# The product of running state and chunk decay, moved from VectorE to GpSimd in a Mamba block

## The chip, the core and the metric

The kernel runs on one NeuronCore of a Trainium2 chip. A core has four compute engines with an instruction stream each: TensorE (PE; it loads weights, PEld, beside its matmuls), VectorE (DVE), ScalarE (ACT) and GpSimd (POOL). A fifth stream, SyncE (SP), issues the transfers. Each stream is worked off in order; the streams meet only at semaphores: an instruction adds to one when it is done, another waits until it has reached a value. Matmuls write to PSUM, eight banks of 128 x 512 f32; GpSimd works in SBUF alone.

The metric is the device time of one execution in microseconds, lower is better.

## The reference

The layer norm of x (2 batches, 512 tokens, 256 columns) feeds two branches, whose results are added to x: a Mamba block with a chunked scan, and a feed-forward block with weights rounded to fp8. The change concerns the scan over chunks:

```python
def step(prev, inp):
    st, dec = inp
    new = prev * jnp.exp(dec)[:, :, None, None] + st
    return (new, prev)
init = jnp.zeros((b, h, p, n), x.dtype)
_, prev_states = jax.lax.scan(step, init, (jnp.moveaxis(states, 1, 0), jnp.moveaxis(dA_chunk, 1, 0)))
...
y_inter = jnp.einsum('bcln,bclh,bchpn->bclhp', Cc, jnp.exp(dA_cs), prev_states)
y = (y_intra + y_inter).reshape(b, s, h, p)
```

A state has 32 heads of 16 rows and 128 columns; the decay has one number per head and chunk.

## The kernel before

The kernel takes chunks of LC = 64 tokens, so each batch has NC = 8 chunks and NT = 4 tiles of 128 tokens; tile n (0 to 7) holds the chunks 2n and 2n + 1. The order on every engine is written out by hand. After the projections, the convolution and the first half of the feed-forward work (up to about 100 us) the last loop runs over the eight tiles, on all engines at once, and the second half of the feed-forward steps (`gate_up`, `fuse_up`, `fuse_low`, `down`) is spread among the tiles.

The state lies in SBUF as 128 (state columns) x 512 (32 heads x 16), in three buffers taken in turn, `state[:, c % 3]`. In tile n:

- TensorE's `chunk_states` (L597) makes the contribution of each chunk from `xw` (GpSimd's product of x, time step and decay, `decayed_x`, L385) into the banks of "s".
- VectorE's `gated` (L1189) takes the finished y of the tile before; then `next_state` is called for the chunks 2n and 2n + 1 (in the last tile of a batch for 2n alone). The first chunk of a batch copies its contribution (L1116). Every other takes the state before times its decay (L1119) and, after waiting for its own product, adds the contribution from PSUM (L1123). That makes 12 products and 12 sums.
- VectorE goes on with `fuse_up`, two `mix_tile`, `x_times_dt` (makes `xdt`), two more `mix_tile`, `scale_inter` and `result`.
- TensorE goes on, after `chunk_states`, with `segments`, `gate_up` and `turn_tokens`, then `out_projection(n - 1)` (L648), and later `from_states` (L609), which reads the states, and `within_chunks`.
- GpSimd does `sum_squares(n - 1)`, two `fuse_low`, `decayed_x(n + 1)`, `reciprocal_rms(n - 1)` and, in three tiles, a pair of `add_ffn`.

The banks are shared by a table, BANKS. Bank 5 holds in turn "s" of chunk 2n + 1 and "out" of tile n - 1. So `out_projection(n - 1)` must wait until VectorE's sum has read "s" 2n + 1, that is for `state_ready`; only chunks 7 and 15, the last of each batch, have no "s" and no such wait. The names of L1119 and L1123 in a trace are `state<-state,decay_all` and `state<-state,bank`.

`xn`, the normalised x (128 x 4 x 256), is read for the last time when TensorE turns the second batch, at about 37 us.

Of the kernel before, what the change touches and what calls it, by code (L numbers as in the profile page):

```python
# [6 lines left out]
ALU = mybir.AluOpType  # L7
# [6 lines left out]
P = 128  # L14
LC = 64
NS = 128
HP = 16
# [53 lines left out]
def mamba_and_ffn_block(nc, x, w_bcdt, w_x, w_z, params, w_out_t, seg_s, seg_l, gate_w, up_w, down_w, down_scale, out):  # L71
    NB, S, DIM = x.shape
    HID = w_z.shape[2]
    H = w_bcdt.shape[2] - 2 * NS
# [3 lines left out]
    NT = S // P  # L78
    NN = NB * NT
    NC = S // LC  # L80
# [12 lines left out]
    with ExitStack() as ctx:  # L93
        def sb(name, shape, dt=F32):
            return ctx.enter_context(nc.sbuf_tensor(name, shape, dt))

        def sem(name):
            return ctx.enter_context(nc.semaphore(name))
# [30 lines left out]
        rstd = sb("rstd", [P, NT])  # L129
        shift = sb("shift", [P, NT])  # L130
        xn = sb("xn", [P, NT, DIM])
        xn_hi = sb("xn_hi", [P, NB, KT, S], F32R)
        xn_lo = sb("xn_lo", [P, NB, KT, S], F32R)
        xbc = sb("xbc", [P, NB, NV, S])
# [13 lines left out]
        decay_all = sb("decay_all", [P, NB, NC, H])  # L148
# [6 lines left out]
        state = sb("state", [P, 3, HID])  # L155
# [51 lines left out]
        cs_high, cs_rest_ready, cs_mid, cs_split, cs_stored, decays_ready = (  # L207
            sem(n) for n in ("cs_high", "cs_rest_ready", "cs_mid", "cs_split", "cs_stored", "decays_ready"))
# [6 lines left out]
        state_scaled, state_ready, inter_done, inter_zero, inter_ready = (  # L215
            sem(n) for n in ("state_scaled", "state_ready", "inter_done", "inter_zero", "inter_ready"))
# [10 lines left out]
        def wait_filled(eng, name, n=0):  # L227

            k, _, fills = JOB[name, n]
            eng.wait_ge(full[k], fills)  # L230
            return bank[k]
# [4 lines left out]
        def states_before(c):  # L236

            return c - c // NC

        def wait_states_made(eng, n):  # L240

            c = 2 * n + 1 if (2 * n + 1) % NC != NC - 1 else 2 * n
            eng.wait_ge(state_ready, states_before(c) + 1)

        def by_head(ap, shape):
            return ap.unsqueeze(2).broadcast_to(shape)
# [97 lines left out]
        def _(pool):  # L344
# [33 lines left out]
            def decayed_x(n):  # L378
                b, t = divmod(n, NT)
                pool.wait_ge(decays_ready, 3 * (b + 1))  # L380
                pool.wait_ge(xdt_ready, n + 1)
                if n >= 2:

                    wait_states_made(pool, n - 2)
                pool.tensor_tensor(xw[:, n % 2, :].rearrange("p (h q) -> p h q", q=HP),  # L385
                                   xdt[:, n % 2, :].rearrange("p (h q) -> p h q", q=HP),
                                   by_head(decay_out[:, b, t, :], [P, H, HP]), ALU.mult).then_inc(xw_ready, 1)

            def fuse_low(k):
                pool.wait_ge(hi_ready, k + 1)  # L390
                if k >= 3:
                    pool.wait_ge(down_done, k - 2)
                pool.tensor_tensor(fuse_lo[:, k % 3, :], fuse[:, k % 3, :], fuse_hi[:, k % 3, :].bitcast(F32),  # L393
                                   ALU.subtract).then_inc(lo_ready, 1)

            def add_ffn(n):
                pool.wait_ge(ffn_out, n + 1)
                pool.tensor_tensor(x_sb[:, n, :], x_sb[:, n, :], ffn[:, n % 2, :], ALU.add).then_inc(ffn_added, 1)

            def sum_squares(n):  # L400
                pool.wait_ge(square_ready, n + 1)
                pool.tensor_tensor(sq2[:, :, :], square[:, 0:2, :], square[:, 2:4, :], ALU.add).then_inc(sq2_ready, 1)
                pool.wait_ge(sq2_ready, n + 1)
                if n:
                    wait_filled(pool, "out", n - 1)
                pool.tensor_tensor(sqsum[:, :], sq2[:, 0, :], sq2[:, 1, :], ALU.add).then_inc(sqsum_ready, 1)

            def reciprocal_rms(n):
                pool.wait_ge(ms_ready, n + 1)
                pool.tensor_tensor(rrms[:, n % 2:n % 2 + 1], ms[:, n % 2:n % 2 + 1], minus_half[:, 0:1],  # L410
                                   ALU.pow).then_inc(rrms_ready, 1)

            def zero_inter(b):

                if b:
                    wait_filled(pool, "y", b * NT - 2)
                pool.memset(inter[0:LC, b * NT % 2, :], 0.0).then_inc(inter_zero, 1)
# [10 lines left out]
            for j in range(NP // 2):  # L428
                fuse_low(j)
                if j == NI + 1:  # L430
                    add_ffn(0)
                    add_ffn(1)
                if j == NI + 2:
                    decayed_x(0)
                if j == NI + 5:
                    cs_low(1)
            fuse_low(NP // 2)
            fuse_low(NP // 2 + 1)
            for n in range(NN + 1):
                k = NP // 2 + 2 * n  # L440
                if 0 < n < NN:
                    sum_squares(n - 1)
                if n == 0:
                    decayed_x(1)
                if k + 2 < NP:
                    fuse_low(k + 2)
                if 0 < n < NN - 1:
                    decayed_x(n + 1)
                if n:
                    reciprocal_rms(n - 1)  # L450
                if k + 3 < NP:
                    fuse_low(k + 3)
                if n == NT - 1:
                    zero_inter(1)
                if n == 1:
                    add_ffn(2)
                    add_ffn(3)
                if n == 3:
                    add_ffn(4)
                    add_ffn(5)  # L460
                if n == 6:
                    add_ffn(6)
                    add_ffn(7)
# [520 lines left out]
        def _(dve):  # L984
# [119 lines left out]
            def next_state(c):  # L1104

                first = c % NC == 0
                b = c // NC
                src = wait_filled(dve, "s", c)
                new = state[:, (c + 1) % 3, :]
                n = states_before(c)  # L1110
                if n >= 3:
                    dve.wait_ge(inter_done, n - 2)
                if c == 0:
                    dve.wait_ge(ffn_q_ready, 3)
                if first:
                    dve.tensor_copy(new, src[:, :]).then_inc(state_ready, 1)  # L1116
                else:
                    dve.wait_ge(state_ready, n)
                    dve.tensor_tensor(new.rearrange("p (h q) -> p h q", q=HP),  # L1119
                                      state[:, c % 3, :].rearrange("p (h q) -> p h q", q=HP),  # L1120
                                      by_head(decay_all[:, b, c % NC, :], [P, H, HP]), ALU.mult).then_inc(state_scaled, 1)
                    dve.wait_ge(state_scaled, n - b)
                    dve.tensor_tensor(new, new, src[:, :], ALU.add).then_inc(state_ready, 1)  # L1123

            def scale_inter(n):
                b, t = divmod(n, NT)
# [142 lines left out]
            for n in range(NN):  # L1269
                k = NP // 2 + 2 * n  # L1270
# [84 lines left out]
```

## Time and profile before

| what | us |
|---|---|
| median of three runs | 206.39 (205.81 to 206.68) |
| the profiled execution | 207.12 |
| its span, first to last instruction | 205.4 |
| TensorE matmuls busy | 166.4 (81%) |
| VectorE busy | 142.5 (69%) |
| ScalarE busy | 99.2 (48%) |
| GpSimd busy | 77.1 (38%) |
| share of the chain that ended last on PE / DVE / POOL | 58% / 23% / 5% |

The shares are means over the whole span. The chain is followed back from the last instruction: at each step to whatever released it. A line of the chain that names an engine says that at this time the end of the kernel hung on that engine. The granted clock of TensorE is 1.00 at 2.4 GHz and 0.50 at 1.2 GHz.

### The profile page before, as it was taken

The numbers are of one execution on the slowest core, as the hardware profiler recorded it, in microseconds if no ns is written. First come the engines' busy times: TensorE is split into PE (matmuls) and PEld (weight loads), VectorE is DVE, ScalarE is ACT, GpSimd is POOL, SyncE is SP. The second block draws the span as 40 slices with busy tenths as digits, with TensorE's granted clock in tenths as the row PEclk, the third lists the DMA queues.
The fourth block names the chain that finished last, engine by engine and source line by source line (L and its number), as shares of the span: only waits on it lengthen the run. The fifth ranks groups of instructions, "written<-read, shape, count | busy, mean of one in ns | idle before, by whom it ended". The sixth has DMA issues, their size and how long they took to land.

```text
span 205.4 us, 3976 instructions
## 1 busy us (share of the span) xinstructions
PE 166.4 (81%) x1546; PEld 129.1 (63%) x1546; DVE 142.5 (69%) x245; ACT 99.2 (48%) x199; POOL 77.1 (38%) x87
## 2 busy tenths in 40 slices
PE   0369195998189999993969989799999978959984
PEld 0257173876178898892557677577867746736653
DVE  0799999888988993614875566857678575485531
ACT  3328516399525676657356344462644734135110
POOL 3109678089321223523104235243455332123511
PEclk9999858799859999998587999999999996996999
DMA  6994210000000000000000000001000010000000
GB/s 194 398 394 154 103 58 0 5 19 15 5 0 3 0 0 0 3 0 19 8 5 6 9 0 19 21 2 34 8 19 16 3 33 6 26 0 3 27 29 26
DMA packets 7394, 8.56 MB, mean 42 GB/s; under 512 B 2912, under 2 KB 6048, under 8 KB 7376
## 3 DMA queue, kind: packets, MB, share of 16 engines
q1 hardware_dynamic: 7088, 8.00, 11.1%
q10 hardware_dynamic: 288, 0.32, 0.6%
q8 instruction: 12, 0.20, 0.4%
q14 instruction: 6, 0.05, 0.1%
HBM read 7.07 MB, written 1.25 MB: 40 GB/s over the span
## 4 chain that ended last, share of the span: by engine, by line
PE 58%; DVE 23%; ACT 5%; POOL 5%; issue 4%; DMA 2%; SPq 0%; DVEq 0%; ACTq 0%; POOLq 0%
PE bank L539 9%; PE bank L648 8%; PE bank L494 7%; PE bank L553 5%; PE bank L597 5%; PE bank L619 4%; PE bank L609 4%; PE bank L628 4%; DVE xbc L1065 4%; DVE state L1119 3%; DVE state L1123 3%; PE bank L586 3%; DVE dtA L1050 3%; PE bank L635 2%; DMA x_sb<-in_x 2%
## 5 line engine op out<-in xcount | busy, mean ns | idle before, releaser
L393 POOL TENSOR_TENSOR fuse_lo<-fuse,fuse_hi 128x256 fp32r<-128x256 f32 x24 | 17.6, 735 | 44.5 <-ACT fuse_hi L863 44.5
L1179 DVE TENSOR_TENSOR mix<-bank,btcb 128x512 f32<-128x512 f32 x32 | 21.3, 685 | 18.2 <-ACT bank L887 18.2
L1065 DVE SCALAR_TENSOR_TENSOR xbc<-bank,par,xbc 128x511 f32<-128x511 f32 (+2 forms) x36 | 25.9, 741 | 1.7 <-ACT xbc L803 1.1
L648 PE MATMUL bank<-woT,sz 128*128 128x256 f32 x64 | 17.5, 417 | 8.0 <-DVE state L1123 7.2
L648 PEld LDWEIGHTS bank<-woT,sz 128*128 128x128 f32 x64 | 12.0, 199 | 11.6 <-DVE state L1123 8.3
L539 PE MATMUL bank<-xn_hi,gate_q 128*128 128x256 f32 x48 | 15.2, 336 | 5.1 <-DVE fuse L1156 4.7
L494 PE MATMUL bank<-xn_hi,w_hi 128*128 128x512 f32 x44 | 17.2, 479 | 2.1 <-DVE xn_lo L1042 1.6
L880 ACT ACTIVATE xdiag<-xdt 64x256 f32<-64x256 f32 x28 | 11.6, 416 | 14.9 <-DVE xdt L1100 14.4
L894 ACT ACTIVATE square<-sz 128x512 f32<-128x512 f32 x8 | 5.0, 630 | 28.2 <-DVE sz L1189 28.2
L887 ACT ACTIVATE bank<-bank 128x512 f32<-128x512 f32 x32 | 17.9, 578 | 0.9 <-PE bank L586 0.7
L586 PE MATMUL bank<-at_l,at_s 76*128 76x128 bf16 x128 | 13.7, 240 | 5.5 <-DVE fuse L1156 3.4
L586 PEld LDWEIGHTS bank<-at_l,at_s 76*128 76x128 bf16 x128 | 8.7, 107 | 14.5 <-issue 5.1
L863 ACT ACTIVATE fuse_hi<-fuse 128x256 fp32r<-128x256 f32 x24 | 10.0, 417 | 14.9 <-DVE fuse L1156 14.7
L494 PE MATMUL bank<-xn_hi,w_lo 128*128 128x512 f32 x44 | 16.0, 450 | 0.0
L494 PE MATMUL bank<-xn_lo,w_hi 128*128 128x512 f32 x44 | 15.9, 447 | 0.0
L385 POOL TENSOR_TENSOR xw<-xdt,decay_out 128x512 f32<-128x512 f32 x8 | 8.5, 1060 | 18.5 <-issue 9.7
L803 ACT ACTIVATE xbc<-bank,par 128x512 f32<-128x512 f32 x12 | 9.3, 778 | 11.9 <-PE bank L494 11.9
L553 PE MATMUL bank<-down_q,fuse_hi 128*128 128x256 f32 x48 | 14.5, 322 | 0.0
L539 PEld LDWEIGHTS bank<-xn_hi,gate_q 128*128 128x128 f32 x48 | 9.8, 204 | 6.4 <-DVE fuse L1156 4.9
L553 PE MATMUL bank<-down_q,fuse_lo 128*128 128x256 f32 x48 | 13.3, 297 | 0.0
L539 PE MATMUL bank<-xn_lo,gate_q 128*128 128x256 f32 x48 | 13.3, 296 | 0.0
L479 PE MATMUL bank<-ident,xn 128*128 128x128 f32 x16 | 4.2, 436 | 11.1 <-DVE xn L1012 8.7
(145 smaller groups left out, 428.7 us busy)
## 6 DMA issues: line engine op xcount, KB each, us to landing
x_sb<-in_x SPq DMA_DIRECT2D x4, 256.0 KB, 7.1
out<-x_sb SPq DMA_DIRECT2D x8, 128.0 KB, 1.7
xbc<-in_gate_w SPq DMA_DIRECT2D x1, 768.0 KB, 7.0
xbc<-in_up_w SPq DMA_DIRECT2D x1, 768.0 KB, 8.9
sz<-in_down_w SPq DMA_DIRECT2D x1, 768.0 KB, 11.5
at_s<-in_seg_s SPq DMA_DIRECT2D x2, 304.0 KB
at_l<-in_seg_l SPq DMA_DIRECT2D x2, 304.0 KB
mix<-in_w_x SPq DMA_DIRECT2D x1, 512.0 KB, 5.5
```

Of the source, the lines that this page charges most:

```text
L393: pool.tensor_tensor(fuse_lo[:, k % 3, :], fuse[:, k % 3, :], fuse_hi[:, k % 3, :].bitcast(F32), ALU.subtract).then_inc(lo_ready, 1)
L494: last = pe.matmul(to[:, :], w[:, k, col:col + P], a[:, b, k, :], start=(n == 0), stop=(n == len(ops) - 1))
L539: last = pe.matmul(to[:, at:at + SH], q[:, kt, i * P:(i + 1) * P], part[:, b, kt, half * SH:(half + 1) * SH], start=(n == 0), stop=(n == 2 ...
L553: last = pe.matmul(to[:, t * DIM:(t + 1) * DIM], part[:, k % 3, t * P:(t + 1) * P], down_q[:, i, :], start=(i == 0 and t == 0 and part is ...
L586: last = pe.matmul(to[:, i * P:(i + 1) * P], at_s[n % 2][:, GM * q + i, :], at_l[n % 2][:, GM * q + i, :], start=True, stop=True)
L597: pe.matmul(to[:, :], btcb[rows, n % 2, 0:P], xw[rows, n % 2, :], start=True, stop=True).then_inc(fill("s", 2 * n + e), 1)
L648: last = pe.matmul(to[:, 0:DIM], sz[:, b, m, t * P:(t + 1) * P], woT[:, m, :], start=(m == 0), stop=(m == NM - 1), skip_group_check=True)
L863: act.activation(fuse_hi[:, k % 3, :], fuse[:, k % 3, :], ACT.Copy).then_inc(hi_ready, 1)
L880: act.activation(pick(xdiag[j * LC:(j + 1) * LC, n % 2, e, :])[:, :, j, :], pick(xdt[e * LC:(e + 1) * LC, n % 2, :])[:, :, j, :], ACT.Copy ...
L887: act.activation(src[:, :], src[:, :], ACT.Exp).then_inc(seg_exp, 1)
L1065: dve.scalar_tensor_tensor(out=xbc[:, b, i, k:S], in0=src[:, 0:S - k], scalar=convw[:, i, TAPS - 1 - k:TAPS - k], in1=xbc[:, b, i, k:S], o ...
L1179: dve.tensor_tensor(mix[:, n % 2, GM * q:GM * (q + 1), :], bank_of("seg", 4 * n + q)[:, :].rearrange("p (g t) -> p g t", g=GM), cb.unsquee ...
```

## The change

GpSimd gets a function `decayed_state(c)`, which multiplies the state before chunk c by the chunk's decay into one of two buffers, `decayed[:, c % 2]`. These are laid over `xn`, whose 1024 columns are exactly two states. VectorE's `next_state` has one instruction left: it adds the contribution to that buffer. `state_scaled`, up to now a wait of VectorE on itself, becomes the hand-over from GpSimd to VectorE.

```diff
         xn = sb("xn", [P, NT, DIM])
+        decayed = xn[:, :, :].rearrange("p t k -> p (t k)").rearrange("p (c q) -> p c q", c=2)
...
+            def decayed_state(c):
+
+                b = c // NC
+                pool.wait_ge(decays_ready, 3 * (b + 1))
+                pool.wait_ge(state_ready, states_before(c))
+                pool.tensor_tensor(decayed[:, c % 2, :].rearrange("p (h q) -> p h q", q=HP),
+                                   state[:, c % 3, :].rearrange("p (h q) -> p h q", q=HP),
+                                   by_head(decay_all[:, b, c % NC, :], [P, H, HP]), ALU.mult).then_inc(state_scaled, 1)
+
...
             for n in range(NN + 1):
                 k = NP // 2 + 2 * n
+                if n < NN and n % NT < NT - 1:
+                    decayed_state(2 * n + 1)
                 if 0 < n < NN:
                     sum_squares(n - 1)
                 if n == 0:
                     decayed_x(1)
+                if n < NN and n % NT < NT - 1:
+                    decayed_state(2 * n + 2)
                 if k + 2 < NP:
                     fuse_low(k + 2)
...
                 if first:
                     dve.tensor_copy(new, src[:, :]).then_inc(state_ready, 1)
                 else:
-                    dve.wait_ge(state_ready, n)
-                    dve.tensor_tensor(new.rearrange("p (h q) -> p h q", q=HP),
-                                      state[:, c % 3, :].rearrange("p (h q) -> p h q", q=HP),
-                                      by_head(decay_all[:, b, c % NC, :], [P, H, HP]), ALU.mult).then_inc(state_scaled, 1)
                     dve.wait_ge(state_scaled, n - b)
-                    dve.tensor_tensor(new, new, src[:, :], ALU.add).then_inc(state_ready, 1)
+                    dve.tensor_tensor(new, decayed[:, c % 2, :], src[:, :], ALU.add).then_inc(state_ready, 1)
```

What stands on VectorE at the start of tile 1, from the end of tile 0 on, before the change:

```order
L1189 TENSOR_TENSOR sz<-bank,sz 128x4x128 [waits sz_ready,bank4_full]
L1119 TENSOR_TENSOR state<-state,decay_all 128x512 [waits state_ready,bank1_full]
L1123 TENSOR_TENSOR state<-state,bank 128x512 [waits state_scaled]
L1119 TENSOR_TENSOR state<-state,decay_all 128x512 [waits state_ready,inter_done,bank5_full]
L1123 TENSOR_TENSOR state<-state,bank 128x512 [waits state_scaled]
L1152 SCALAR_TENSOR_TENSOR fuse<-fuse,bank 128x256 [waits gate_ready]
```

And the same place in the changed program (its line numbers are shifted by the added lines; L1199 is `gated`, L1133 the sum of `next_state`, L1162 the first step of `fuse_up`):

```order
L1199 TENSOR_TENSOR sz<-bank,sz 128x4x128 [waits sz_ready,bank4_full]
L1133 TENSOR_TENSOR state<-xn,bank 128x512 [waits state_scaled,bank1_full]
L1133 TENSOR_TENSOR state<-xn,bank 128x512 [waits state_scaled,inter_done,bank5_full]
L1162 SCALAR_TENSOR_TENSOR fuse<-fuse,bank 128x256 [waits gate_ready]
L1166 SCALAR_TENSOR_TENSOR fuse<-bank,guscale,fuse 128x256 [waits scales_ready,tanh_applied]
```

The two products are gone from VectorE; each sum now waits for GpSimd as well as for its bank.

GpSimd's tile 1, behind the last `fuse_low` of tile 0, before the change:

```order
L402 TENSOR_TENSOR sq<-square 128x256 [waits square_ready]
L406 TENSOR_TENSOR sqsum<-sq 128x128 [waits sq2_ready]
L393 TENSOR_TENSOR fuse_lo<-fuse,fuse_hi 128x256 [waits down_done,hi_ready]
L385 TENSOR_TENSOR xw<-xdt,decay_out 128x512 [waits state_ready,xdt_ready,decays_ready]
L410 TENSOR_TENSOR rrms<-ms,minus_half 128x1 [waits ms_ready]
L393 TENSOR_TENSOR fuse_lo<-fuse,fuse_hi 128x256 [waits down_done,hi_ready]
```

And in the changed program (L395 is `decayed_state`, L412 and L416 `sum_squares`, L403 `fuse_low`, L386 `decayed_x`, L420 `reciprocal_rms`):

```order
L395 TENSOR_TENSOR xn<-state,decay_all 128x512 [waits state_ready,decays_ready]
L412 TENSOR_TENSOR sq<-square 128x256 [waits square_ready]
L416 TENSOR_TENSOR sqsum<-sq 128x128 [waits sq2_ready]
L395 TENSOR_TENSOR xn<-state,decay_all 128x512 [waits state_ready,decays_ready]
L403 TENSOR_TENSOR fuse_lo<-fuse,fuse_hi 128x256 [waits down_done,hi_ready]
L386 TENSOR_TENSOR xw<-xdt,decay_out 128x512 [waits state_ready,xdt_ready,decays_ready]
L420 TENSOR_TENSOR rrms<-ms,minus_half 128x1 [waits ms_ready]
L403 TENSOR_TENSOR fuse_lo<-fuse,fuse_hi 128x256 [waits down_done,hi_ready]
```

The product for chunk 2n + 1 = 3 stands ahead of `sum_squares`, the one for chunk 2n + 2 = 4, which is added in the next tile, behind it and ahead of `fuse_low`.

## Rows read from the trace of the kernel before

**Rows 1.** Chain of waits, tiles 1, 2, 4, 6: start us, us, what.

```profile
115.76 0.70 DVE state L1119
116.49 0.70 DVE state L1123
117.31 0.84 DVE state L1119
118.17 0.70 DVE state L1123
...
129.09 0.70 DVE state L1119
...
154.36 0.70 DVE state L1116
155.18 0.85 DVE state L1119
156.05 0.70 DVE state L1123
...
180.79 0.70 DVE state L1119
...
183.92 2.80 PE bank L648 x8
```

**Rows 2.** Who waited for whom: us in total, times, longest us.

```profile
PE bank L648 <- DVE state L1123: 7.2, 5, 2.2
```

**Rows 3.** Timeline of TensorE, tiles 1, 4, 5: start, us, instruction [idle before].

```profile
118.91 2.00 PE L648 MATMUL bank<-woT,sz 128*128 128x256 f32 x8 [1.17 <-DVE state L1123]
...
156.79 1.99 PE L648 MATMUL bank<-woT,sz 128*128 128x256 f32 x8 [0.46 <-DVE state L1123]
...
170.09 2.62 PE L648 MATMUL bank<-woT,sz 128*128 128x256 f32 x8 [2.17 <-DVE state L1123]
```

**Rows 4.** Line L1119: duration ns min/median/max, first and last start us.

```profile
L1119 DVE TENSOR_TENSOR state<-state,decay_all x12: 692/694/836, 102.6 to 193.0; 128x512 f32<-128x512 f32 x12
```

**Rows 5.** The same for the lines L385 and L402 on GpSimd.

```profile
L385 POOL TENSOR_TENSOR xw<-xdt,decay_out x8: 1057/1060/1064, 83.3 to 186.5; 128x512 f32<-128x512 f32 x8
...
L402 POOL TENSOR_TENSOR sq<-square x7: 734/903/913, 116.1 to 193.3; 128x256 f32<-128x256 f32 x7
```

**Rows 6.** Timeline, two places where VectorE and GpSimd hand over.

```profile
7.11 1.02 POOL L362 TENSOR_TENSOR rstd<-var_eps,minus_half 128x4 f32<-128x4 f32 x1 [4.70 <-DVE var_eps L1005]
...
8.17 1.38 DVE L1012 TENSOR_SCALAR xn<-x_sb,meanvar,rstd 128x256 f32<-128x256 f32 x4 [1.15 <-POOL rstd L362]
...
158.70 0.68 DVE L1100 TENSOR_TENSOR xdt<-bank,dtok 128x512 f32<-128x512 f32 x1
...
159.51 1.06 POOL L385 TENSOR_TENSOR xw<-xdt,decay_out 128x512 f32<-128x512 f32 x1 [0.67 <-issue]
```

**Rows 7.** Timeline of VectorE in tile 0, behind its state.

```profile
104.25 0.42 DVE L1152 SCALAR_TENSOR_TENSOR fuse<-fuse,bank 128x256 f32<-128x256 f32 x1 [0.23 <-ACT fuse L856]
...
105.42 1.29 DVE L1179 TENSOR_TENSOR mix<-bank,btcb 128x512 f32<-128x512 f32 x2 [0.23 <-ACT bank L887]
```

**Rows 8.** Timeline of GpSimd, a weight rounding and the end of tile 3.

```profile
15.81 4.13 POOL L368 TENSOR_TENSOR xbc<-xbc,state 128x1536 f32<-128x1536 f32 x1 [7.68 <-DVE state L1035]
...
152.97 1.41 POOL L398 TENSOR_TENSOR x_sb<-x_sb,ffn 128x256 f32<-128x256 f32 x2
```

**Rows 9.** Windows: stretch, us, PE, PEld, DVE, ACT, POOL busy, PEclk, DMA share, GB/s.

```profile
104.40:106.17 1.77, 0.00 (x0) 0.00 (x1) 1.51 (x4) 1.73 (x5) 0.00 (x0) 1.00 0.00 0
106.50:109.50 3.00, 3.00 (x20) 2.57 (x19) 0.81 (x2) 2.09 (x5) 1.75 (x2) 0.50 0.01 3
...
118.91:122.00 3.09, 3.09 (x25) 2.63 (x25) 2.55 (x5) 0.86 (x3) 1.10 (x2) 1.00 0.00 0
...
170.09:172.71 2.62, 2.62 (x10) 2.04 (x11) 1.74 (x3) 0.82 (x2) 0.74 (x1) 0.73 0.02 6
172.71:175.00 2.29, 2.29 (x21) 1.90 (x19) 0.69 (x1) 1.37 (x5) 0.31 (x1) 0.56 0.00 0
```

## The prediction

> **What bounds the kernel now.** I read first the chain of waits, then who waited for whom, then the timeline of VectorE, GpSimd and TensorE around the state updates, and last the granted clock. From 114 us on, the chain runs in eight tiles of about 13 us. It lies on TensorE, except at one place in tiles 1, 2, 4, 5 and 6: there it leaves TensorE when the chunk states arrive, goes through four VectorE instructions (product, sum, product, sum) and returns at the output projection L648 [rows 1, 3]. In tile 1 that is 115.76 to 118.91 us, 3.15 us; in tile 6, the last of its kind, 180.79 to 183.92, 3.13 us; tiles 2 and 5 look the same. In tile 4 the batch begins anew, the first state is a copy, and copy, product, sum take 154.36 to 156.79, 2.43 us [rows 1, 3]. The reason for the return to L648 is bank 5: out(n-1) may only be written when the state of chunk 2n+1 has been read out of it. TensorE's other work in between does not fill the time: it stood still before L648 five times, 7.2 us in all, the longest 2.2 us [rows 2]. In tile 1 it waits 1.17 us, in tile 4 0.46, in tile 5 2.17 [rows 3]. So whatever comes off these VectorE steps in tiles 1, 2, 5 and 6, TensorE gains, up to the length of those waits. Tiles 3 and 7 update one state only and L648 does not wait for it; in tile 0 there is no output projection.
>
> **What goes away.** Twelve products (L1119), 692 to 836 ns each, median 694 [rows 4]. Two in each of tiles 1, 2, 5 and 6; one in tiles 0, 3, 4 and 7. In tiles 3 and 7 the gain is nothing, since nobody on the chain waits there.
>
> **What is added.** GpSimd makes the same product, 128x512 f32 by a decay per head. The trace has this very form on GpSimd, xw from xdt and decay_out: 1057 to 1064 ns, eight times [rows 5]. I take 1.06 us. The even chunk's product (2n in tile n) is made a tile earlier, as soon as the state before it is there, and is ready long before its sum; its whole 0.72 us of VectorE time goes from the chain. Its cover is the time until the next tile's states, 118.17 + 0.69 to 129.09 in tile 1, 10 us [rows 1]. The odd chunk's product cannot be moved ahead: its input is the sum just made. So VectorE now stops between two sums for a round trip, which I call T: hand-over to GpSimd, product, hand-over back. First hand-over: xdt ends at 158.70 + 0.68 = 159.38 and xw starts at 159.51, 0.13 us. Way back: rstd ends at 7.11 + 1.02 = 8.13, VectorE starts on it at 8.17, 0.04 us; I take 0.05 [rows 6]. T = 0.13 + 1.06 + 0.05 = 1.24 us. Behind VectorE's new wait stand fuse_up, the mix tiles and x_times_dt; in tiles 1, 2, 5 and 6 they all start earlier than before, since the whole pair ends earlier.
>
> **The sum by tile.** Tiles 1, 2, 5, 6: before 3.14 us (mean of 3.15 and 3.13). After: sum 0.69, T 1.24, sum 0.69, and 0.05 until L648 (118.17 + 0.69 to 118.91) = 2.67. Gain 0.47 each, 1.88 in all. It fits into TensorE's waits of 1.17 to 2.17 us. Behind L648 the chain stays on TensorE until the next tile, so the gain is kept.
> Tile 4: copy 0.69, T, sum 0.69, 0.05 = 2.67 against 2.43, a loss of 0.24. It is not covered: TensorE already waits 0.46 there [rows 3].
> Tile 0 has the same longer copy-product-sum, 0.24 later on VectorE. Before the next two steps VectorE sits idle 0.23 us twice, for ScalarE's fuse and for the exponentials [rows 7], so at most some hundredths come through; I count 0.
> Net: -1.88 + 0.24 = -1.64 us. For any T the sum is 5T - 7.84 (four gains of 1.71 - T, one loss of T - 1.00, from the same terms).
>
> **GpSimd's queue.** The odd product is now queued ahead of sum_squares(n-1), the even one ahead of fuse_low(k+2), decayed_x(n+1) and the reciprocal. sum_squares starts later by the odd product; its taker, the one-column matmul L665, stands near the end of TensorE's tile. xw and fuse_low(k+2) are taken a tile later. All that GpSimd gains is 12 x 1.06 = 12.7 us in a span of 205. What could hold the odd product up is the work of the tile before: in tile 4 the nearest, two add_ffn that end at 152.97 + 1.41 = 154.38, while the state is there at 155.05 [rows 1, 8]. It is free in time.
> On contention: an L1119 that runs beside sq2 takes 836 instead of 692 ns, and sq2 903 or more instead of 734 [rows 4, 5]; both read SBUF with two inputs. With the product gone, every VectorE operation of the loop has a PSUM operand, and xw beside such operations always took 1.06. So I leave T unstretched.
>
> **Bounds of T.** Low: two hand-overs of 0.04 us with 1.06 us, 1.14: net -2.14. High: the product stretched as sq2 was, 1.06 x 903/734 = 1.30, with two hand-overs of 0.13: 1.56, net -0.04. I take 1.24, since the row of the same form has eight equal values.
> The Trainium skill, GPSIMD Engine Reference, section 4.1 (Engine selection), says to leave elementwise products to VectorE because GpSimd takes about twice as long with two inputs. Here the rows give 1060 against 694 ns, a ratio of 1.53. At twice VectorE's time, an estimate from that page, the product would take 1.39 us, T would be 1.57, and the sum zero.
>
> **The rivals.** All times are against the median of 206.39.
> Clock: after the waits of 2.17 us in tiles 5 and 6, TensorE's granted clock goes from 1.00 to 0.50 for a stretch (1.2 instead of 2.4 GHz); windows with 0.73 over 2.62 us and 0.56 over 2.29 us, TensorE busy throughout, lose 0.71 + 1.01 = 1.7 us [rows 9]; tile 6 looks alike. After the 1.17 us wait of tile 1 the clock stays at 1.00; after 1.77 us without TensorE work in tile 0 it is 0.50 [rows 9]. The new waits in tiles 5 and 6 are 2.17 - 0.47 = 1.70 us, between the two and close to the one that cost. One slow stretch less gives 204.75 - 1.7 = 203.1; both less, 201.4. For it: the waits shrink. Against: 1.77 was enough. The forecast keeps both stretches.
> Long round trip: GpSimd's product in this place is stretched, or the queue reaches it late. T from 1.35 to 1.75 gives 205.3 to 207.3; at 1.5 it is 206.0: no difference to be seen. For it: a 128x1536 addition took GpSimd 4.13 us [rows 8], which is 1.38 us per 512 columns. Against: the xw rows.
> Slower: the odd product's round trip becomes the bound. From T = 1.57 the change loses, and at T = 1.9 it costs 5 x 1.9 - 7.84 = 1.7 us, 208.1. That needs 1.38 us of product and a third to half a microsecond of hand-over or queue, at every one of the five tiles. No hand-over row is that long.
> That the change does not do what it says, I rule out: the order of the changed program has twelve products on GpSimd and none on VectorE.
>
> **How the numbers follow.** The profiled execution took 207.12 us (span 205.4, 1.7 around it), the median of the runs is 206.39; the gain is taken off the median: 206.39 - 1.64 = 204.75, so 204.8. Forecast (both slow-clock stretches stay, T 1.14 to 1.35): 0.46, with 204.2 to 205.3 of its own. One stretch less: 0.24 at 203.1. Both less: 0.06 at 201.4. Long round trip: 0.18 at 206.0. Slower: 0.06 at 208.1. A measurement of this kernel can tell about 0.5%, 1.0 us, from no change. Faster by over that: 0.46 + 0.24 + 0.06 = 0.76; same 0.18; slower 0.06. The range takes in the one-stretch case with some of T's low end, 202.7, and of the long round trip all up to the high bound of T, 206.4; left out are both stretches less, slower, and the end of the long round trip, together under 0.2.
>
> **What would show it.** In the changed profile the chain in tiles 1, 2, 5 and 6 should read sum, GpSimd product, sum, L648, with 2.6 to 2.7 us from the first to the last; the GpSimd product at 1.06; VectorE waiting for GpSimd about 1.2 us before five or six of the sums; sq2 at 734 rather than 903; tile 4 longer by a quarter of a microsecond; TensorE's wait before L648 at 0.7 in tile 1 and 1.7 in tile 5. Wrong would be: a GpSimd product that starts well after the state is there, one well over 1.06, or a new wait of TensorE behind L648 that takes the gain back. A span shorter by over 3 us would mean the clock.

## The result and the profile after

The changed kernel takes 204.13 us (median of eight runs, 203.03 to 204.81); beside it the kernel before took 206.01 (205.07 to 207.27). The ratio is 0.990, with an interval of 0.986 to 0.994: about 2 us faster. Direction and range were right, and the predicted 204.8 lies at the upper edge of the runs. It was counted from 206.39, the median of the first three runs of the kernel before; its eight runs here have a median 0.4 us lower.

The profiled execution took 204.36 us, against 207.12 before. This is the head of its page: span, busy time of each engine, and the shares of the chain that ended last.

```profile
span 202.6 us, 3988 instructions
...
PE 164.2 (81%) x1546; PEld 127.7 (63%) x1546; DVE 133.6 (66%) x233; ACT 99.5 (49%) x199; POOL 87.7 (43%) x99
...
PE 57%; DVE 22%; POOL 8%; ACT 5%; issue 5%; DMA 2%; DVEq 0%; POOLq 0%; ACTq 0%
```

VectorE has lost 8.9 us of work and GpSimd has gained 10.6. On the chain VectorE's share fell by one point and GpSimd's rose by three: the products of the odd chunks (2n + 1) did not leave the path that sets the end, they changed engines on it. The chain of waits in tile 1 (start us, us, what; "issue", DVEq and POOLq are the hand-overs; DVEq and POOLq are entries of VectorE's and GpSimd's stream that only wait) answers to [rows 1]:

```profile
115.97 0.70 DVE state L1133
116.67 0.03 issue
116.70 0.02 POOLq L394
116.72 0.09 issue
116.81 1.07 POOL xn L395
117.88 0.03 issue
117.90 0.05 DVEq L1132
117.95 0.04 issue
118.00 0.70 DVE state L1133
```

and in tile 4, where the first state of the batch is a copy (L1130):

```profile
153.74 0.70 DVE state L1130
154.57 1.07 POOL xn L395
155.77 0.70 DVE state L1133
156.51 1.99 PE bank L662 x8
```

Product, sum, product, sum is now sum, GpSimd's product, sum, as forecast. From the start of the first sum to L662 it is 118.74 - 115.97 = 2.77 us in tile 1, and 2.76 in tiles 5 and 6; from the first product to L648 it was 3.14. In tile 4 it is also 2.77, where it was 2.43. TensorE's waits before the output projection (timeline, tiles 1, 4, 5) answer to [rows 3]:

```profile
118.74 1.99 PE L662 MATMUL bank<-woT,sz 128*128 128x256 f32 x8 [0.78 <-DVE state L1133]
...
156.51 1.99 PE L662 MATMUL bank<-woT,sz 128*128 128x256 f32 x8 [0.79 <-DVE state L1133]
169.43 1.99 PE L662 MATMUL bank<-woT,sz 128*128 128x256 f32 x8 [1.80 <-DVE state L1133]
```

**Where the time went.** A fixed mark in each tile is the start of its 64 within-chunk matmuls in the chain (L628 before, L642 after). From mark to mark, after against before: tile 1 -0.39, tile 2 -0.38, tile 3 -0.06, tile 4 +0.33, tile 5 -1.94, tile 6 -0.37, tile 7 -0.18; up to tile 0's mark +0.21; in sum -2.8, the difference of the two spans. Tile 5 stands out. Its L662 takes 1.99 us where L648 took 2.62 [rows 3], and the granted clock says why. These are windows of TensorE from L662 on in tiles 5 and 6 (stretch, us, PE, PEld, DVE, ACT, POOL busy, clock, DMA share, GB/s), to compare with [rows 9]:

```profile
169.43:173.76 4.33, 4.33 (x37) 3.66 (x39) 2.05 (x4) 2.45 (x7) 2.42 (x3) 1.00 0.02 5
181.32:185.54 4.22, 4.21 (x20) 3.47 (x22) 2.41 (x5) 1.71 (x5) 2.42 (x3) 0.60 0.02 4
```

The stretch at the lower clock in tile 5 is gone; the one in tile 6 is still there. This is one execution of each kernel; whether the others lost the same stretch is not shown.

### The profile page after: what moved, and what is told of

It reads as the page before. It is cut to its first block, busy times and chain, and to the rows that moved or that the text cites. A ratio compares the mean times of both kernels' runs of the same rounds, so it can differ in the third digit from the quotient of the medians.

```text
span 202.6 us, 3988 instructions
## 1 busy us (share of the span) xinstructions
PE 164.2 (81%) x1546; PEld 127.7 (63%) x1546; DVE 133.6 (66%) x233; ACT 99.5 (49%) x199; POOL 87.7 (43%) x99
## 4 chain that ended last, share of the span: by engine, by line
PE 57%; DVE 22%; POOL 8%; ACT 5%; issue 5%; DMA 2%; DVEq 0%; POOLq 0%; ACTq 0%
PE bank L553 9%; PE bank L662 8%; PE bank L508 7%; PE bank L567 5%; PE bank L611 5%; PE bank L633 4%; DVE xbc L1079 4%; PE bank L642 4%; PE bank L623 4%; DVE state L1133 3%; DVE dtA L1064 3%; PE bank L600 3%; POOL xn L395 3%; PE bank L649 2%; POOL xbc L369 2%
## 5 line engine op out<-in xcount | busy, mean ns | idle before, releaser
L403 POOL TENSOR_TENSOR fuse_lo<-fuse,fuse_hi 128x256 fp32r<-128x256 f32 x24 | 17.6, 734 | 36.8 <-ACT fuse_hi L877 36.8
L662 PE MATMUL bank<-woT,sz 128*128 128x256 f32 x64 | 17.1, 410 | 6.8 <-DVE state L1133 6.0
L395 POOL TENSOR_TENSOR xn<-state,decay_all 128x512 f32<-128x512 f32 x12 | 12.7, 1059 | 17.9 <-DVE state L1133 13.0
L662 PEld LDWEIGHTS bank<-woT,sz 128*128 128x128 f32 x64 | 12.0, 198 | 10.4 <-DVE state L1133 7.2
L1133 DVE TENSOR_TENSOR state<-xn,bank 128x512 f32<-128x512 f32 x12 | 8.3, 688 | 10.1 <-POOL xn L395 8.0
L567 PE MATMUL bank<-down_q,fuse_hi 128*128 128x256 f32 x48 | 13.9, 310 | 0.0
```

The source lines that it names most:

```text
L395: pool.tensor_tensor(decayed[:, c % 2, :].rearrange("p (h q) -> p h q", q=HP), state[:, c % 3, :].rearrange("p (h q) -> p h q", q=HP), by_ ...
L567: last = pe.matmul(to[:, t * DIM:(t + 1) * DIM], part[:, k % 3, t * P:(t + 1) * P], down_q[:, i, :], start=(i == 0 and t == 0 and part is ...
L662: last = pe.matmul(to[:, 0:DIM], sz[:, b, m, t * P:(t + 1) * P], woT[:, m, :], start=(m == 0), stop=(m == NM - 1), skip_group_check=True)
L1133: dve.tensor_tensor(new, decayed[:, c % 2, :], src[:, :], ALU.add).then_inc(state_ready, 1)
```

## The experiments

The kernels were run in three groups, each with runs of the kernel before beside it (medians 206.64, 206.4 and 206.51 us); a ratio is taken within its group, with its 95% interval in brackets. A second measure is needed beside the medians. The program up to tile 0 is nearly the same in all these kernels, and yet it takes 111.6 to 114.2 us; TensorE's clock is low there at different places (two windows stand under even_busy). Each kernel has one trace, so how much of this differs from execution to execution of the same kernel is not shown. So the table also gives the time from mark to mark, which leaves this out (us, from the one trace of each kernel; the last column runs from tile 0's mark to the end of the span).

| kernel | up to tile 0 | tile 1 | tile 4 | tile 5 | tiles 6 + 7 | from tile 0 on |
|---|---|---|---|---|---|---|
| before | 113.06 | 13.33 | 12.60 | 13.83 | 19.23 | 92.3 |
| after | 113.27 | 12.94 | 12.93 | 11.89 | 18.68 | 89.3 |
| even_on_pool | 112.42 | 12.60 | 12.61 | 11.55 | 17.76 | 87.1 |
| odd_on_pool | 114.19 | 13.67 | 12.93 | 14.28 | 19.65 | 94.2 |
| before_busy | 113.92 | 13.31 | 12.60 | 12.28 | 18.65 | 90.2 |
| after_busy | 112.65 | 12.93 | 12.94 | 11.89 | 18.09 | 88.75 |
| after_one_wait | 113.68 | 12.84 | 12.83 | 11.79 | 17.99 | 88.2 |
| odd_split | 114.11 | 12.67 | 12.66 | 11.63 | 17.83 | 87.4 |
| odd_behind_squares | 114.19 | | | | | 94.1 |
| even_squares_late | 111.60 | 12.46 | 12.47 | 11.42 | 17.61 | 86.4 |
| even_late_ffn | 112.34 | 12.47 | 12.45 | 11.41 | 16.95 | 85.7 |
| even_busy | 113.82 | 12.62 | 12.60 | 11.57 | 17.77 | 87.1 |

The chain of odd_behind_squares leaves TensorE at some marks, so its tiles are not listed.

### Each half of the change alone: even_on_pool and odd_on_pool

In the first, GpSimd makes only the product for chunks 2n, a tile ahead; the odd one is taken out of its queue (first lines) and goes back to VectorE (`next_state`, the lines after that).

```diff
-                if n < NN and n % NT < NT - 1:
-                    decayed_state(2 * n + 1)
...
+                elif c % 2 == 1:
+                    dve.wait_ge(state_ready, n)
+                    dve.tensor_tensor(new.rearrange("p (h q) -> p h q", q=HP),
+                                      state[:, c % 3, :].rearrange("p (h q) -> p h q", q=HP),
+                                      by_head(decay_all[:, b, c % NC, :], [P, H, HP]), ALU.mult).then_inc(state_scaled, 1)
+                    dve.wait_ge(state_scaled, n - b)
+                    dve.tensor_tensor(new, new, src[:, :], ALU.add).then_inc(state_ready, 1)
```

> Only the even chunk's product (made a tile ahead) is on GpSimd; the odd one stays on VectorE. Theory: the even product's place ahead of time gives the whole gain of the change, and the odd product's trip through GpSimd (0.15 + 1.06 + 0.13 = 1.34 us between the two sums in the changed kernel) takes back 0.5 us of it per tile and 0.34 in tile 4. Then the stretch from the first sum to L648 is 0.69 + 0.13 + 0.69 to 0.83 + 0.03 + 0.69 + 0.05 = 2.3 to 2.4 us in tiles 1, 2, 5 and 6 (before 3.14, changed 2.77) and 2.43 in tile 4 as before: 2.9 to 3.4 us faster than before from the steps alone, about 203; TensorE's waits in tiles 5 and 6 shrink to 1.4 us, and if the clock then stays up, up to 3.4 more, about 200. Rival: the gain comes from VectorE having less work altogether, so with half of the products given back half of the gain goes: about 205.

Measured: 201.31 us, ratio 0.9745 (0.9716 to 0.9774). The chain in tile 1:

```profile
115.12 0.70 DVE state L1138
...
115.95 0.85 DVE state L1131
...
116.82 0.70 DVE state L1135
...
117.56 1.99 PE bank L660 x8
```

From the first sum to L660 it is 2.44 us, 0.70 less than before, the whole product. Tile 4 is back at 12.61. The waits of TensorE in tiles 5 and 6 are down to 1.46 and 1.47 us, and both stretches at the lower clock are gone. The rival, that half of the work moved brings half of the gain, is refuted.

The second is the mirror image:

```diff
-                if n < NN and n % NT < NT - 1:
-                    decayed_state(2 * n + 2)
...
+                elif c % 2 == 0:
```

with the same product and sum on VectorE behind it.

> Only the odd chunk's product is on GpSimd; the even one stays on VectorE. Theory: the round trip of 1.34 us costs more than the 0.13 + 0.83 + 0.03 us that it replaces; the stretch from the first product to L648 becomes 0.69 + 0.03 + 0.69 + 1.34 + 0.69 + 0.05 = 3.5 us in tiles 1, 2, 5 and 6 (before 3.14) and 2.77 in tile 4 (before 2.43): 4 x 0.35 + 0.34 = 1.7 us slower than before, about 207.7. Rival (less VectorE work is what counts): half of the measured gain, about 205.

Measured: 209.85 us, ratio 1.0139 (1.010 to 1.018), 2 us more than expected. The chain in tile 1:

```profile
116.90 0.70 DVE state L1131
...
117.63 0.70 DVE state L1135
...
118.46 1.07 POOL xn L395
...
119.64 0.70 DVE state L1138
...
120.39 1.99 PE bank L660 x8
```

Here it is 3.49 us, 0.35 more than before. The five tiles lose 0.33 to 0.45 each, 1.9 together; the other 1.1 us of the longer span lie ahead of tile 0, where the programs do not differ in these products. So the even product carries all of the gain, and the odd product gives part of it back: 2.2 of 5.2 us by the last column of the table, the clock included (even_on_pool 87.1, the changed kernel 89.3, before 92.3).

### The clock taken out of the comparison: before_busy and after_busy

Five matmuls, whose result nobody reads, fill part of TensorE's wait in tiles 5 and 6, in the kernel before and in the changed one:

```diff
+            def keep_busy():
+                pe.wait_ge(*read_out("gu", NP - 1))
+                for i in range(5):
+                    pe.matmul(bank_of("gu", NP - 1)[:, :], w_hi[:, 0, 0:P], xn_hi[:, 0, 0, :], start=True, stop=True)
...
+                if n in (5, 6):
+                    keep_busy()
                 if n:
                     out_projection(n - 1)
```

> The kernel before with five more matmuls of 128x512 on TensorE (their result is read by nobody) in tiles 5 and 6, in the wait before the output projection, about 1.2 us each time; nothing is left out. Theory: the 2.17 us waits there bring the slow clock, and each slow stretch costs 1.7 us: with the waits filled to about 1.0 us the clock stays at 1.00 in tiles 5 and 6 and the time falls by up to 3.4 us, about 202.6 to 203. Rival: the slow stretches are covered by other engines, or come from something else: no change, 206.

> The changed kernel with the same five matmuls in tiles 5 and 6; nothing is left out. With the clock up in both kernels there, only the state steps differ: theory of the steps 4 x 0.38 - 0.34 = 1.2 us faster than the kernel before with the same filling, so about 201.4 to 201.8, 4.2 to 4.6 us faster than before. Rival (the change gained by the clock alone): the same time as the kernel before with the filling, 202.6 to 203.

Measured: 205.22 us (0.9913, 0.9883 to 0.9944) and 203.54 (0.9847, 0.9818 to 0.9876), both about 2 us more than expected. In the timeline of before_busy the wait in tile 5 is 1.03 us in place of 2.17 [rows 3]:

```profile
170.97 1.99 PE L648 MATMUL bank<-woT,sz 128*128 128x256 f32 x8 [1.03 <-DVE state L1131]
```

L648 takes 1.99 us there and 2.00 in tile 6, where it took 2.62 and 2.80 [rows 1, 3]. Tile 5 gains 1.55 us, about the 1.7 that [rows 9] gave; but tiles 6 and 7 gain 0.58 together, not another 1.7. That makes 2.1 us by the marks and 1.4 by the medians, where two such stretches at 1.7 would be 3.4. With the clock at 1.00 on both sides, the change itself is worth 90.2 - 88.75 = 1.4 us from tile 0 on, and 1.7 by the medians.

The chain of before_busy in tile 6 shows why the second stretch cost so little:

```profile
183.10 0.75 DVE ffn L1208 x2
183.85 1.20 DVE mix L1187 x2
185.04 0.61 DVE xdt L1108
...
189.20 0.69 DVE inter L1143
...
189.93 0.66 PE bank L635 x4
```

With a fast TensorE, the end of tile 6 does not hang on it: the chain runs from VectorE's states over a feed-forward result, mix, xdt, ScalarE's work and inter, and TensorE stands still 0.95 us before L635. In the kernel before it comes to that line later and without a wait, although its clock was as low in tile 6 as in tile 5: over the 4.58 us from L648 on, 0.63 in both, 1.7 us lost each time. These are the two windows of the kernel before (columns as in [rows 9]), and the line:

```profile
170.09:174.67 4.58, 4.58 (x25) 3.69 (x25) 2.30 (x4) 2.14 (x5) 1.06 (x1) 0.63 0.01 4
183.92:188.50 4.58, 4.58 (x20) 3.53 (x22) 2.41 (x5) 2.06 (x5) 1.06 (x1) 0.63 0.02 4
...
191.21 0.66 PE L635 MATMUL bank<-ident,inter 128*128 128x128 f32 x4
```

So a slow TensorE used up that wait first.

### The way back from GpSimd: after_one_wait

The odd sum waits for `state_scaled`, `inter_done` and its bank. Here a tiny write to a scratch column takes the last two waits, ahead of the sum; nothing else changes.

```diff
                 else:
+                    if c % 2:
+                        dve.memset(spare[:, c:c + 1], 0.0)
                     dve.wait_ge(state_scaled, n - b)
```

> The changed kernel with a one-column memset (into a tile that nothing reads) on VectorE ahead of each odd chunk's sum. The memset carries the waits for the bank and for the readers of the old state, so that the sum itself waits for GpSimd alone. Theory: the way back from GpSimd, 0.13 us in the changed kernel, is long because the sum has two or three waits; with one it is 0.03 to 0.04, as between product and sum before and in the kernel with the split product. Then 2.67 instead of 2.77 us from the first sum to L648, 0.5 us less over five tiles, about 203.6. Rival: the 0.13 us belong to GpSimd's end of a 128x512 product: unchanged, 2.77 us and 204.1.

Measured: 203.61 us (0.9866, 0.982 to 0.9912). The timeline of tile 1, VectorE and GpSimd:

```profile
117.02 0.06 DVE L1134 MEMSET spare<- 128x1 f32 x1
...
117.22 1.06 POOL L396 TENSOR_TENSOR xn<-state,decay_all 128x512 f32<-128x512 f32 x1 [3.78 <-DVE state L1136]
...
118.31 0.69 DVE L1136 TENSOR_TENSOR state<-xn,bank 128x512 f32<-128x512 f32 x1 [1.23 <-POOL xn L396]
```

GpSimd ends at 117.22 + 1.06 = 118.28 and the sum starts at 118.31: 0.03 us in place of 0.13. So the 0.13 us do not belong to the end of GpSimd's product. But they do not follow from the number of waits either, as the expectation has it. In tile 2 of the changed kernel both sums have three waits (GpSimd's product, `inter_done`, the bank). The chain there:

```profile
127.83 1.07 PE bank L611 x3
...
128.92 0.70 DVE state L1133
...
129.75 1.07 POOL xn L395
130.82 0.03 issue
130.85 0.05 DVEq L1132
130.90 0.04 issue
130.94 0.70 DVE state L1133
```

The even sum, whose bank comes last, starts 0.02 us after TensorE (127.83 + 1.07 to 128.92); the odd sum, for which GpSimd comes last, starts 0.12 us after GpSimd, with the entry DVEq L1132 in between. L1132 is the line of the wait for `state_scaled`. The late wait is dear where it stands as an entry of its own ahead of the instruction, and cheap where it is the one that the sum itself carries; after_one_wait leaves the sum that one alone, and no DVEq stands on its chain. VectorE waits 1.23 instead of 1.33, and tiles 1, 4 and 5 are 0.10 shorter each. The medians of this kernel and of the changed one cannot be told apart; the tiles can. (From tile 0 on it gains 1.1 us, as TensorE's clock also stays up in tile 6, after a wait of 1.70 us there and in tile 5.)

### Queue and length of the round trip: odd_behind_squares and odd_split

In the first, the odd product stands behind `sum_squares(n - 1)` in GpSimd's queue instead of ahead of it.

```diff
-                if n < NN and n % NT < NT - 1:
-                    decayed_state(2 * n + 1)
                 if 0 < n < NN:
                     sum_squares(n - 1)
+                if n < NN and n % NT < NT - 1:
+                    decayed_state(2 * n + 1)
```

> The changed kernel, but the odd product stands behind sum_squares(n-1) in GpSimd's queue instead of ahead of it. Theory: the squares keep GpSimd until about 0.8 us after the first sum is there; the round trip grows from 1.34 to about 2.1 us, five tiles x 0.75 = 3.7 us slower than the changed kernel, and TensorE's waits in tiles 5 and 6 pass 2.2 us again, so a slow-clock stretch returns: 208 to 209.5. Rival (GpSimd has idle time enough): the same as the changed kernel, 204.

Measured: 207.45, 210.0, 211.4 and 211.57 us, too wide apart for a ratio; the fastest is 1.05 us over the median of the kernel before. VectorE in tile 1, and TensorE in tile 5:

```profile
119.70 0.69 DVE L1133 TENSOR_TENSOR state<-xn,bank 128x512 f32<-128x512 f32 x1 [2.12 <-POOL xn L395]
...
173.47 3.44 PE L662 MATMUL bank<-woT,sz 128*128 128x256 f32 x8 [2.57 <-DVE state L1133]
```

VectorE waits 2.12 us, TensorE 2.57, and the lower clock is back in tile 5, with 3.44 us for L662. In tile 6 TensorE waits 2.57 us too, and there the clock stays at 1.00 and L662 takes 1.99 us. From tile 0 on the trace takes 94.1 us, 1.8 more than before the change. This is the mechanism of the prediction's "slower" rival: one function in the wrong place of the queue turns the gain into a loss.

In the second, GpSimd makes heads 0 to 15 of the odd product and VectorE heads 16 to 31 at the same time:

```diff
-                pool.tensor_tensor(decayed[:, c % 2, :].rearrange("p (h q) -> p h q", q=HP),
...
+                nh = H // 2 if c % 2 else H
+                pool.tensor_tensor(decayed[:, c % 2, 0:nh * HP].rearrange("p (h q) -> p h q", q=HP),
...
+                    if c % 2:
+                        nh = H // 2
+                        dve.wait_ge(state_ready, n)
+                        dve.tensor_tensor(decayed[:, 1, nh * HP:].rearrange("p (h q) -> p h q", q=HP),
+                                          state[:, c % 3, nh * HP:].rearrange("p (h q) -> p h q", q=HP),
+                                          by_head(decay_all[:, b, c % NC, nh:], [P, nh, HP]), ALU.mult).then_inc(state_scaled, 1)
```

> The changed kernel, but of the odd product GpSimd makes heads 0 to 15 and VectorE heads 16 to 31 at the same time. Theory: the hand-overs, 0.15 and 0.13 us, are fixed, and GpSimd's part falls from 1.06 to about 0.73 us (what 128x256 takes there), so 1.01 us between the two sums instead of 1.34, and 2.44 us from the first sum to L648 instead of 2.77: 1.5 us less than the changed kernel, about 202.5. Second theory (shared reads): both halves read SBUF with two inputs at once, the GpSimd half is stretched to 0.9 and the gain is half of that, 203.3. Rival: the hand-over grows with what VectorE has to do, no gain.

Measured: 203.24 us (0.9817, 0.9769 to 0.9865). The timeline of tile 1:

```profile
117.64 0.43 DVE L1136 TENSOR_TENSOR xn<-state,decay_all 128x256 f32<-128x256 f32 x1
117.65 0.89 POOL L396 TENSOR_TENSOR xn<-state,decay_all 128x256 f32<-128x256 f32 x1 [4.58 <-DVE state L1140]
118.58 0.69 DVE L1140 TENSOR_TENSOR state<-xn,bank 128x512 f32<-128x512 f32 x1 [0.51 <-POOL xn L396]
```

GpSimd's half takes 0.89 us beside VectorE's. Alone it was not measured: half of a whole product would be 0.53 us, and the 128x256 sum of squares takes 0.72 undisturbed. The way back is 0.04 us here (117.65 + 0.89 to 118.58). The stretch is 2.50 us, 0.27 better than in the changed kernel and no better than VectorE alone (2.44).

### A better version: even_squares_late, even_late_ffn and even_busy

even_squares_late is even_on_pool with `sum_squares(n - 1)` behind the even product in GpSimd's queue, so that it no longer runs beside VectorE's odd product.

```diff
-                if 0 < n < NN:
-                    sum_squares(n - 1)
                 if n == 0:
                     decayed_x(1)
                 if n < NN and n % NT < NT - 1:
                     decayed_state(2 * n + 2)
+                if 0 < n < NN:
+                    sum_squares(n - 1)
```

> Like the kernel with only the even product on GpSimd, but sum_squares(n-1) stands behind the even product in GpSimd's queue, so that it no longer runs beside VectorE's odd product. Theory of the shared reads: that product, 0.85 us there, falls to 0.69 and the stretch from the first sum to L648 from 2.44 to 2.28 us; five tiles, 0.6 to 0.8 us in all, about 200.6. Rival: the squares now come late for their matmul, or the product's 0.85 us has another cause: no gain, 201.3, or slower.

Measured: 201.46 us (0.9731, 0.9685 to 0.9777). The line of VectorE's product (ns min/median/max), first in even_on_pool:

```profile
L1131 DVE TENSOR_TENSOR state<-state,decay_all x6: 692/838/846, 102.1 to 177.2; 128x512 f32<-128x512 f32 x6
```

and in even_squares_late:

```profile
L1131 DVE TENSOR_TENSOR state<-state,decay_all x6: 692/692/694, 101.3 to 175.8; 128x512 f32<-128x512 f32 x6
```

846 ns has become 692 and the stretch 2.29 us; from tile 0 on it is 0.7 us less in the trace, which the medians do not show.

even_late_ffn moves one feed-forward result of tile 6 behind `x_times_dt`, out of the chain that before_busy had shown:

```diff
-                if n in (3, 6):
-                    ffn_result(n // 3 + 1)
+                if n == 3:
+                    ffn_result(2)
...
                     x_times_dt(n + 1)
+                    if n == 6:
+                        ffn_result(3)
```

> The kernel with the even product on GpSimd and the squares behind it; besides, in tile 6 VectorE makes ffn_result(3) after x_times_dt instead of right after the states. Theory: in tile 6 the clock's 1.7 us were worth only 0.6 us because the chain there runs over VectorE and ScalarE (states, ffn_result 0.75 us, mix, x_times_dt, spread_x, exponentials) to the transposed inter matmul, which waited about 1 us; without ffn_result in that row the wait falls to about 0.3 us and the kernel gains 0.7 us: about 200.7, 0.970 of before. Rival: the wait there has another cause, or ffn_result now delays the mix tiles: no gain, 201.4.

Measured: 200.58 us (0.9721, 0.9683 to 0.9759). The wait of TensorE's weight load before L647 (us in total, times, longest) in even_squares_late:

```profile
PEld bank L647 <- DVE inter L1150: 0.9, 1, 0.9
```

and in even_late_ffn:

```profile
PEld bank L647 <- DVE inter L1150: 0.3, 1, 0.3
```

Tiles 6 and 7 are 0.66 us shorter. By the trace this is the best version, 85.7 us from tile 0 on; the intervals of it, even_squares_late and even_on_pool overlap, and all three are faster than both kernels of the change.

even_busy is even_on_pool with the matmuls of before_busy.

> The kernel with only the even product on GpSimd, with five more matmuls of 128x512 on TensorE (read by nobody) in tiles 5 and 6, in the wait before L648. Theory: with waits of 1.4 us the clock stays up there already, so the filling changes nothing: the same as without, 0.974 to 0.975 of before. Rival: in part of the executions a slow stretch is still there, and the filling takes it away: up to 1.5 us less.

Measured: 202.68 us (0.9811, 0.9774 to 0.9848), 1.4 us over even_on_pool, a miss. But every tile takes what it takes in even_on_pool, within 0.02; the 1.4 us lie ahead of tile 0, where the two programs are the same. The window from 50 to 65 us of even_on_pool:

```profile
50.00:65.00 15.00, 9.99 (x45) 8.33 (x45) 13.68 (x20) 6.85 (x15) 4.52 (x6) 0.77 0.02 4
```

and of even_busy:

```profile
50.00:65.00 15.00, 9.71 (x35) 7.91 (x34) 13.43 (x20) 6.43 (x13) 4.15 (x5) 0.66 0.01 3
```

The granted clock is 0.77 in one and 0.66 in the other. So medians of two such kernels may differ by over 1 us through a part that no edit touched. Why the clock falls differently there was not found.

## Why the prediction came out as it did

**The place and the shape: right.** The chain left TensorE at the same five places and came back to the output projection over sum, GpSimd's product, sum. All twelve products took 1053 to 1062 ns on GpSimd, as xw had [rows 5]. The rule cited from the Trainium skill, GPSIMD Engine Reference, section 4.1 (Engine selection), of about twice VectorE's time, would have made it 1.39 us by the prediction's estimate; the measured ratio is 1.06 / 0.69 = 1.53, and the measurement decides.

**The round trip T: mis-sized, 1.34 instead of 1.24.** Of its three terms the product was right. The hand-over to GpSimd measured 0.15 where 0.13 was put. The way back is the miss: 0.05 was taken from rstd [rows 6], and it measured 0.13 (117.87 to 118.00). The instruction that waits for rstd has one wait and carries it itself; the sum has three, and the one that comes last stands ahead of it as an entry of its own (DVEq L1132). after_one_wait shows that this is the cause and not GpSimd's product: with the other waits taken by an earlier instruction the way back is 0.03. That it is the place of the late wait and not the number of waits, the even sum in tile 2 shows, with three waits and 0.02 us. The right row was on record. The odd product of the kernel before, with the same bank and `inter_done` waits, started 0.12 us after the sum that released it (117.31 against 116.49 + 0.70) [rows 1]. The nearest row is the one with the same waits, the same one of them late, not the one with the same pair of engines.

**The sum by tile.** With T = 1.34 the prediction's own formula, 5T - 7.84, gives -1.14, and 205.25 us, the slow edge of the case that it forecast. From mark to mark, four gains of 0.38 (0.47 forecast) and a loss of 0.33 in tile 4 (0.24 forecast) give -1.2, against -1.64. In tiles 3 and 7 another 0.06 and 0.18 came off, where nothing had been counted. After_busy against before_busy gives the same 1.4 with the clock even.

**GpSimd's queue and contention: right.** The odd product started 0.15 us after its state, and odd_behind_squares prices the other case. sq2 took 722 to 743 ns (median 723), not 903 [rows 5], and no product on GpSimd was stretched. One reading was off: in tile 1 of the kernel before the slow sq2 (116.14 to 117.05) runs beside the first L1119, which takes 0.69 us, and the slow L1119 (117.31) beside the addition behind sq2, which takes 0.46 as it does alone; the one that starts later is stretched, not both. even_on_pool, even_squares_late and odd_split show the rule behind that: a VectorE product with both inputs in SBUF takes up to 846 instead of 692 ns beside GpSimd's squares, and GpSimd's half product 890 beside VectorE's. The Trainium skill, SBUF — State Buffer, section "Who interferes with whom", says that VectorE with two SBUF inputs contends with a GpSimd instruction that reads SBUF, and with at most one it does not; the traces agree on both.

**The clock: the rival came half true, and its price half wrong.** The forecast kept both slow stretches. In the trace one went, in tile 5, worth 1.56 us beyond the steps' 0.38. The prediction gave that case 0.24, so it should be said plainly: the steps brought 0.4 us less than the sum, and a clock gain that the forecast did not count stands in for it. That the measured time fell so near the forecast is in part luck. The steps alone would have given 206.39 - 1.2 = 205.2. The price of 1.7 us for each stretch held in tile 5 (1.55 in before_busy) but not in tile 6 (0.58): the window gave what TensorE lost, and 1.1 us of it was cover, since VectorE and ScalarE would have held up tile 6 anyway (0.95 us of that shows as TensorE's wait in before_busy). The step that failed is "tile 6 looks alike": its clock rows are alike, its chain is not. Nor did the wait decide as the prediction weighed it: in after_one_wait, with the 1.70 us that it forecast, the clock stayed up in both tiles.

**What adds up and what does not.** From tile 0 on, the two profiled executions differ by 3.0 us; the medians differ by 1.9. The profiled execution of before lay 1.1 us over its median in that comparison, that of after 0.2 over its own; where that 1.1 us lay can't be read from one trace.

**The rest.** "Slower" did not come: T would have had to reach 1.57. "Long round trip" began at T = 1.35, a hundredth above what was measured, but its mechanisms, a stretched product or a late queue, did not come. That the odd product costs more on GpSimd than on VectorE (odd_on_pool) was in the terms, T = 1.24 against VectorE's own 0.98 [rows 1], but the prediction did not say that half of the change works against it.

## What to carry to other kernels

Work that moves to a slower engine pays where its input is there long before its result is wanted, and costs where it stands between two steps of the first engine: split the change by that question before costing it. Price a hand-over by a row whose reader has the same waits as the one in question and the same one of them late, and if the other waits can be taken by an earlier instruction, let them be. A window at the lower clock gives what TensorE lost; the end of the kernel loses only what the other engines' chain does not cover. Where the clock falls differently from kernel to kernel, compare tile by tile and not only medians.

## What the runs showed of the hardware

- VectorE starts 0.02 to 0.04 us after the release if it carries the late wait itself, alone (the sum in after_one_wait) or with two others long met (the even sum in tile 2 of the changed kernel); it starts 0.12 to 0.13 us after it if, of three waits, the late one stands as an entry of its own ahead of it (DVEq in the chain). From VectorE to GpSimd it was 0.15 with such an entry (POOLq), and 0.13 for xw [rows 6].
- Where VectorE and GpSimd both read SBUF and VectorE has two inputs there, the instruction that starts later is stretched in part: VectorE's product by 0.15 us beside squares, GpSimd's sq2 by 0.18 us beside the product in the kernel before. GpSimd's half product, started 0.01 us behind VectorE's, took 0.89 us beside 0.43 us of VectorE.
- TensorE's clock does not follow from the length of the wait alone. After 2.17 us of waiting it fell in tiles 5 and 6 of the kernel before [rows 9], after 2.57 us in tile 5 of odd_behind_squares but not in tile 6, after 1.80 us in tile 6 of the changed kernel but not in tile 5, after 1.46 us in neither tile of even_on_pool. What else decides stays open.
